# Edge sums in blocks of 512 rows, and memory attention run together with the tropical layer, by groups of four graphs

### Which function is being tuned?

```python
x = x + L0_gnn(ln(x), adj)        # 1 masked attention with an MLP
x = x + L0_ffn(ln(x), edge_index) # 2 524288 edges between any two of 8192 tokens, gates 4 experts
x = x + L1_gnn(ln(x), adj)        # 3 graph layer g1
x = x + L1_ffn(ln(x))             # 4 tropical layer
x = x + L2_gnn(ln(x), adj)        # 5 graph layer g2
x = x + L2_ffn(ln(x))             # 6 six routed experts
x = x + L3_gnn(ln(x), adj)        # 7 graph layer g3
x = x + L3_ffn(ln(x))             # 8 memory attention

# 2, the part over the edges: sums over the edges by their target
ee = exp(e - e_max[dst])
denom = segment_sum(ee, dst); agg = segment_sum(h[src] * alpha, dst)
# 4, per token, 512 outputs: max over 128 sums, then 8 lines above and 8 below, gate, and a product
t = max(xx[:, None, :] + Wt[None, :, :], axis=-1) + bt
trop = s * max(t * sl_cvx + of_cvx) + (1 - s) * min(t * sl_ccv + of_ccv)
out = (g * trop + (1 - g) * gelu(xf @ Wc + bc)) @ Wd + bd
# 8, per token and head: the 16 best of 16384 keys (product keys), rows of two tables mixed
# by a softmax, then causal attention within one graph (512 tokens, 8 heads)
k = einsum('bnhk,bnhkd->bnhd', kv_scores, keys_table[ind])
v = einsum('bnhk,bnhkd->bnhd', kv_scores, values_table[ind])
```

### What was edited?

The edge sums use 4 blocks of 512 low rows and 16 high places: a column of edges is now 8 products of 128x128 with 320 columns in place of 16 with 160. VectorE's spread doubles, is_low is half as wide and moves from VectorE to ScalarE as two activations (Abs, Relu), and all of the look-up one-hots go to VectorE. After block 3 the kernel goes by groups of four graphs: the tropical layer of group 0 alone, then for each group blocks 5 to 7, and then one program with memory attention of this group and the tropical layer of the next (the last group has memory attention alone). In it the 512 units of the tropical layer are dealt out evenly over the 32 rounds of each of 18 slots (one tile of memory attention each, one slot ahead and one behind). A round gathers 4 tokens in place of 8, the ring keeps 4 rounds, spread of the tropical layer has 2 buffers in place of 4, and loops in this stage are written out in full. The no-operations behind waits are gone there.

```diff
     @contextmanager
+    def group(self, first, count):
+
+        whole = self.x, self.mean, self.rstd
+        tiles = slice(first * TILES, (first + count) * TILES)
+        self.x, self.mean, self.rstd = self.x[:, tiles, :], self.mean[:, tiles], self.rstd[:, tiles]
+        self.graphs, self.tiles = count, count * TILES
+        yield
+        self.x, self.mean, self.rstd = whole
+        self.graphs, self.tiles = GRAPHS, ALL_TILES
+
...
-    COLS = HIGH * F
+    NEAR = 512
+    NEAR_BLOCKS, FAR = NEAR // P, TOKENS // NEAR
+    COLS = FAR * F
     SPLITS = 3
     PARTS, KEPT_BITS = 2, 12
     TOGETHER = 4
-    BY_ACT = 3
     HALF = BATCH // 2
     WIDE = HALF * P
     GROUP = 512
     GROUPS = WIDE // GROUP
     STACKED = SPLITS * HIGH * HEADS
-    PER_BANK = 3
     F16, F32R = mybir.dt.float16, mybir.dt.float32r
...
-                            for b in range(BLOCKS - BY_ACT):
+                            for b in range(BLOCKS):
...
                             for c in which:
-                                r = c % RING
-
-                                dve.wait_ge(s_sum, START + m * BATCH + c + 1)
-                                dve.nop(nofuse=True)
                                 if c % TOGETHER == 0:
+                                    dve.wait_ge(s_sum, START + m * BATCH + c)
+                                    dve.nop(nofuse=True)
                                     for q in range(PARTS):
                                         dve.tensor_tensor(
                                             spread[c // TOGETHER % 2][:, q, :, :, :],
-                                            parts[k][:, q, c:c + TOGETHER, :].unsqueeze(2).to_broadcast([P, TOGETHER, HIGH, F]),
-                                            is_high[k][:, c:c + TOGETHER, :].unsqueeze(3).to_broadcast([P, TOGETHER, HIGH, F]),
+                                            parts[k][:, q, c:c + TOGETHER, :].unsqueeze(2).to_broadcast([P, TOGETHER, FAR, F]),
+                                            is_high[k][:, c:c + TOGETHER, :].unsqueeze(3).to_broadcast([P, TOGETHER, FAR, F]),
                                             ALU.mult).then_inc(s_spread, 1)
-                                dve.tensor_scalar(is_low[r][:, :], numbers[:, :], low_f[k][:, c:c + 1], None,
-                                                  ALU.is_equal).then_inc(s_hot, 1)
...
+                        def columns(m, k, which):
+                            if which.start == 0:
+                                act.wait_ge(s_ishigh, START + m * 2 + 1)
                                 act.nop(nofuse=True)
-                            act.wait_ge(s_got, START + (m * 2 + half) * GROUPS)
-                            act.nop(nofuse=True)
-                            base = (m * 2 + half) * BY_ACT
-                            for j in range(BY_ACT):
-                                b = BLOCKS - BY_ACT + j
-                                r = (half * BY_ACT + j) % 2
-                                if not (isinstance(m, int) and base + j < 2):
-                                    act.wait_ge(s_turned_too, START + base + j - 1)
+                            for c in which:
+                                r = c % RING
+                                if not (isinstance(m, int) and m == 0 and c < 2):
+                                    act.wait_ge(s_hot, START + m * BATCH + c - 1)
                                     act.nop(nofuse=True)
-                                act.activation(apart[r][:, :], low_row[k][:, half * WIDE:(half + 1) * WIDE], ACT.Abs,
-                                               bias=minus_lane[:, b:b + 1], scale=1.0).then_inc(s_apart, 1)
-                                act.wait_ge(s_apart, START + base + j + 1)
+                                act.activation(apart[c % 2][:, :], numbers[:, :], ACT.Abs, bias=minus_low[k][:, c:c + 1],
+                                               scale=1.0).then_inc(s_apart, 1)
+                                act.wait_ge(s_apart, START + m * BATCH + c + 1)
                                 act.nop(nofuse=True)
-                                act.activation(hot[half][:, b, :], apart[r][:, :], ACT.Relu, bias=one[:, :],
-                                               scale=-1.0).then_inc(s_turned_too, 1)
+                                act.wait_ge(s_sum, START + m * BATCH + c + 1)
+                                act.nop(nofuse=True)
+                                act.activation(is_low[r][:, :], apart[c % 2][:, :], ACT.Relu, bias=one[:, :],
+                                               scale=-1.0).then_inc(s_hot, 1)
...
-                                for b in range(BLOCKS):
+                                for b in range(NEAR_BLOCKS):
                                     for q in range(PARTS):
                                         last = pe.matmul(region(b), is_low[r][:, b * P:(b + 1) * P],
                                                          spread[c // TOGETHER % 2][:, q, c % TOGETHER, :, :
...
+def memory_and_tropical(core, io, heads, top, remembered, mapped):
...
+    GROUP, RING = 4, 4
+    ROUNDS = P // GROUP
...
+    RANK_AT = {1: 0, 2: 1, 4: 2, 5: 3, 9: 4, 12: 5, 15: 6, 18: 7}
+    FILL_AT = {0: 0, 3: 1, 7: 2, 14: 3}
+    CANDS_AT = {6: 0, 19: 1}
+    FINAL_AT = {7: 0, 10: 1, 13: 2, 16: 3, 20: 4, 21: 5, 23: 6, 24: 7}
+    WEIGH_AT, WEIGHED_AT, TURN_AT, ROWS_AT = 25, 26, 27, 28
+    NORM_AT, PROJECT_AT = 29, (30, 31)
+    QUERY_AT, VALUE_AT = (0, 1), (2, 3)
+    SCORE_AT = {4 + 3 * h: h for h in range(H)}
+    TOP_AT = {5 + 3 * h: h for h in range(H)}
+    TURNED_AT = {6 + 3 * h: h for h in range(H)}
+    PV_AT = {7 + 3 * h: h for h in range(H)}
+    ADD_AT = {8 + 3 * h: h for h in range(H)}
...
+    def schedule():
+
+        rounds = mem_rounds()
+        if not rounds:
+            return [(None, None, range(UNITS), range(CHUNKS * PIECES) if WALKS else ())]
+        first, last = 4, (NT + 1) * ROUNDS
+        plan, done = [], 0
+        for at, (slot, k) in enumerate(rounds):
+            due = UNITS * min(max(at + 1 - first, 0), last - first) // (last - first)
+            tail = range(k, k + 1) if WALKS and slot == NT else ()
+            plan.append((slot, k, range(done, due), tail))
+            done = due
+        return plan
...
-    AHEAD = 4
...
+    AHEAD = 2
...
+                def mem_round(slot, k):
+                    if slot >= 1:
+                        T = slot - 1
+                        if k in QUERY_AT:
+                            project_query(T, QUERY_AT.index(k))
+                        if k in VALUE_AT:
+                            weigh_values(T, VALUE_AT.index(k))
+                        if k in PV_AT:
+                            values(T, PV_AT[k])
+                        if k in SCORE_AT:
+                            scores(T, SCORE_AT[k])
+                        if k in TURNED_AT:
+                            turn_prob(T, TURNED_AT[k])
+                    if slot + 1 < NT:
...
+                def casts(n):
+                    w, d = n // D, n % D
+                    if w % PASSES == 0 and d % ROWS == 0:
+                        pe.wait_ge(s_stack[d // ROWS], START + (w // PASSES + 1) * (SPLITS * 16))
+                    row = choose[:, d % ROWS:d % ROWS + 1].to_broadcast([SPLITS * ROWS, P])
+                    for g in range(2):
+                        pe.wait_ge(s_spread, START + n * 2 + g + 1)
+                        pe.matmul(cast[g][:, :], row, stacked[:, d // ROWS, g * NODES:(g + 1) * NODES],
+                                  start=True, stop=True).then_inc(s_cast, 1)
...
+                def unit(n):
+                    w, s = n // D, trop_steps(n // D, n % D)
+                    casts(n)
+                    if s is not None and w:
+                        chunk_step(w, s)
+                        if w % 2 and w // 2 + 1 < N_PAIRS and s in TURN_STEPS:
+                            turn_tokens(w // 2 + 1, TURN_STEPS.index(s))
...
+                for slot, k, units, tail in schedule():
+                    if slot is not None:
+                        mem_round(slot, k)
+                    for n in units:
+                        unit(n)
+                    for s in tail:
+                        chunk_step(WALKS, s)
+                    if slot is not None and 0 <= slot < NT:
+                        mix_rows(slot, k)
+                if WALKS:
+                    put_out(WALKS * CHUNKS - 1)
...
                             elu=True, keep_neg=True)
         if wanted(4):
             with core.stage():
-                tropical_layer(core, io["wt"], io["trop_cols"], io["sl_cvx"], io["of_cvx"], io["sl_ccv"], io["of_ccv"],
-                               io["wc"], io["wg"], io["wd"], io["bd"])
-        if wanted(5):
-            with core.stage():
-                row_statistics(core, core.x)
-                graph_layer(core, "g2", io["adj"], io["g2_w"], io["g2_row"], io["g2_col"], slope=0.0, over_rows=False,
```

(103 more changed lines are left out.)

1525 lines of the change are left out of this document (636 added, 889 removed).

### Where does the old version spend its time?

The page is one execution under the profiler, slowest core; times in us unless marked ns, Lnnn a source line. Parts: engine busy times, 40 slices in busy tenths (PEclk is TensorE's granted clock), DMA queues, the critical chain, the costliest instruction groups (busy, mean ns, idle before and its releaser), DMA issues. The chain is left out here.

```text
span 30480.0 us, 478819 instructions
## 1 busy us (share of the span) xinstructions
PE 24418.7 (80%) x143247; PEld 20318.7 (67%) x143374; DVE 18931.8 (62%) x39102; ACT 8555.3 (28%) x12815; POOL 15229.1 (50%) x12500
## 2 busy tenths in 40 slices
PE   8989999999999994444444437578888989888888
PEld 6669999999999972111111114478888888888888
DVE  5557777777777745999999972444444444344443
ACT  2333333333333322455555542200000000000000
POOL 2147777777777721000000010167777777777776
PEclk9989999999999996555555556755555555555555
DMA  0011111111111100000000000033333333333333
GB/s 22 9 37 33 35 33 34 33 33 33 35 33 34 33 13 25 2 2 2 2 2 2 2 18 6 25 92 102 104 103 103 103 103 103 103 103 103 103 103 100
DMA packets 662954, 1497.58 MB, mean 49 GB/s; under 512 B 218918, under 2 KB 293800, under 8 KB 660906
## 3 DMA queue, kind: packets, MB, share of 16 engines
q0 software_dynamic: 524288, 1116.47, 15.3%
q1 hardware_dynamic: 137386, 365.99, 3.6%
HBM read 1468.39 MB, written 6.95 MB: 48 GB/s over the span
## 5 line engine op out<-in xcount | busy, mean ns | idle before, releaser
L2495 POOL DMA_INDIRECT f_ring<-in_table,f_rowsT x8192 | 8022.0, 979 | 2593.5 <-issue 2483.5
L1558 POOL DMA_INDIRECT f_from_src<-source_table,f_src_row x4096 | 6540.7, 1597 | 2647.4 <-DVE f_src_row L1601 1477.2
L1820 PE MATMUL bank<-f_spread,f_is_low 128*128 128x160 f32 x65536 | 7424.8, 276 | 0.0
L1820 PEld LDWEIGHTS bank<-f_spread,f_is_low 128*128 128x128 f32 x65536 | 7356.6, 192 | 0.0
L2952 PE MATMUL bank<-f_mix,f_ring 128*128 128x8 f32 x16384 | 4449.7, 345 | 803.7 <-DMA f_ring<-in_table,f_rowsT 801.6
L2146 DVE SCALAR_TENSOR_TENSOR f_acc<-f_spread,f_wt,f_acc 128x1024 f32<-128x1024 f32 x4064 | 4879.6, 1277 | 136.2 <-ACT f_spread L2254 136.2
L2952 PEld LDWEIGHTS bank<-f_mix,f_ring 128*128 128x128 f32 x16384 | 4244.6, 317 | 936.6 <-issue 931.3
L2043 PE MATMUL bank<-f_stacked,f_select 96*128 96x512 bf16 x4096 | 2178.6, 579 | 3036.7 <-ACT f_spread L2254 3007.9
L2953 PE MATMUL bank<-f_mix,f_ring 128*128 128x8 f32 x16384 | 4524.6, 350 | 0.0
L263 POOL TENSOR_SCALAR g_bias<-g_adj 128x2048 bf16<-128x2048 int32 x48 | 348.5, 7260 | 8287.0 <-DMA g_adj<-in_adj 7370.8
L2953 PEld LDWEIGHTS bank<-f_mix,f_ring 128*128 128x128 f32 x16384 | 4263.4, 318 | 0.0
(11 more groups left out here) (377 smaller groups left out, 26184.8 us busy)
## 6 DMA issues: line engine op xcount, KB each, us to landing
f_low_row<-dst_bits SPq DMA_DIRECT2D x256, 512.0 KB, 3.9
f_high_row<-dst_bits SPq DMA_DIRECT2D x256, 512.0 KB, 4.7
f_ring<-in_table,f_rowsT POOLq DMA_INDIRECT x8192
g_adj<-in_adj SPq DMA_DIRECT2D x64, 1024.0 KB, 5.2
f_from_src<-source_table,f_src_row POOLq DMA_INDIRECT x4096, 2.9
f_stacked<-f_parts SPq DMA_DIRECT2D x96, 64.0 KB, 2.0
out<-x_resident SPq DMA_DIRECT2D x1, 4096.0 KB, 15.9
f_src<-in_edges SPq DMA_DIRECT2D x1, 2048.0 KB, 8.2
```

The source lines that it names most:

```text
L1558: pool.indirect_dma_start(out=from_src[k][:, c, :], out_offset=None, in_=scratch[0][:, :], in_offset=bass.IndirectOffsetOnAxis(ap=src_row[ ...
L1820: last = pe.matmul(region(b), is_low[r][:, b * P:(b + 1) * P], spread[c // TOGETHER % 2][:, q, c % TOGETHER, :, :].rearrange("p h f -> p ( ...
L2495: pool.indirect_dma_start(out=ring[k % RING][:, j, :], out_offset=None, in_=table[:, :], in_offset=bass.IndirectOffsetOnAxis(ap=rowsT[b][: ...
```

### What were the times without the change?

| | |
|---|---|
| median of three | 30471.8 us (30462.75 to 30529.88) |
| profiled execution | 30481.91 us, span 30480.0 us |
| busy: PE, DVE | 24418.7 us (80%), 18931.8 us (62%) |
| busy: POOL, ACT | 15229.1 us (50%), 8555.3 us (28%) |
| instructions | 478819 |

### What was predicted before the run?

TensorE was taken to bind the edge loop before, with GpSimd close after; in joint programs GpSimd, TensorE and VectorE are all full. 30472 - 1400 - 2400 + 300 = 26,970, say 26,900 us, range 25,400 to 28,400.

### Did it help?

The edit saved 8.9% of the run time.

The kernel takes 27775.92 us (27726.18 to 27802.22, four runs) against 30483.58 us: a ratio of 0.9108, 95% interval 0.9089 to 0.9127. The stages follow one another, so the two traces can be set side by side.

| stage | before | after | difference |
|---|---|---|---|
| up to the edge loop | 1781 | 1781 | 0 |
| edge loop | 9250 | 8521 | -729 |
| rest of block 2, block 3 | 1089 | 1087 | -2 |
| tropical layer and memory attention | 5835 + 10709 = 16544 | 1528 + 3346 + 3344 + 3346 + 2809 = 14373 | -2171 |
| blocks 5 to 7 | 1816 | 507 + 513 + 508 + 510 = 2038 | +222 |

A forecast was written before the change was run, and what follows sets the result against it.

The forecast's parts named there:

- The main cause: Memory attention and tropical layer: joint program 3.35 ms where the parts took 2.65 + 1.5; three save about 2400 us.
- The joint program: Memory attention with tropical layer: 195 us a tile, from about 164 GpSimd, 184 TensorE, 165 VectorE; 3.35 ms in all.
- the two extra slots: Joint program: about 110 us for each of two slots beyond its tiles.
- engines taking their work in a fixed order: Joint program: all engines full, interleaving in order adds waits, so 195 us a tile was taken.
- The programs that run alone: Tropical layer alone for one group and memory attention alone for another: stay as they are.
- Blocks 5 to 7 in four parts: Blocks 5 to 7: more fills and loads give back about 300 us.
- The edge loop: Edge loop: 1.9 us a column, 4096 columns 7800 us in place of 9200, 1400 us saved.
- The estimate for TensorE: Edge loop: 320-column product 141 to 183 ns, eight 1.1 to 1.5 us, TensorE 1.6 to 1.95 us a column.
- The strongest other way: Whole kernel: edge loop saves nothing, joint programs' times add, plus extra slots and restaging: 30,800 us; chance of slower 0.06.

### Why was the prediction nearly right, and where it missed?

**The main cause, running memory attention and the tropical layer together: right.** With the two as separate programs, all else as changed, the kernel took 30798.49 us in place of 27775.92. So the overlap is worth 3023 us, 1008 for each of three joint programs, and it is the main cause of the gain: more than the whole of its 2708 us. The edge loop adds 729 us, and going by groups and the rewriting take the rest back. It works because the two had different limits: memory attention alone left VectorE idle more than half of the time (1142 of 2775 us busy), and the tropical layer alone used no GpSimd and less than half of TensorE.

**The joint program: 3.35 ms forecast, 3346 us measured, in part by luck.** A tile (128 gathers) was put at 195 us and takes 196 in the middle of the program, but 191 over all 16; the two extra slots were put at 220 us and take 285. The parts were off in both directions. TensorE was put at 184 us a tile and is busy 175 (1599 of 1800 us, in which 1170 gathers ran). VectorE was put at 165 and is busy 154; the schedule deals the tropical layer's units over 540 rounds, nearly 17 slots, and not over 16 tiles or all 18 slots. GpSimd was put at 164, its pace alone, but its gathers lengthen from about 0.98 to 1.11 us beside the tropical layer, which with the issue makes 179. Most of that comes from gathers that begin while VectorE runs the first maximum of a pair: 1493 ns on average. The forecast named TensorE as the fullest engine; the runs show GpSimd as the nearest bound. With the mixing products of the value rows left out a joint program fell from 3346 to 3179 us, with half of the tropical layer's maxima cut from 1024 to 128 columns to 3201 us, with both to 3137 us, and there GpSimd waited for TensorE only 1.2 of 1300 us, against 115.9 in the changed kernel. So 209 us of a joint program are gone once TensorE and VectorE have less to do. That they come from engines taking their work in a fixed order, as the forecast has it, fits the waits but no run changed the order.

**The programs that run alone: forecast as unchanged, 200 us dearer.** Memory attention of a group takes 2809 us where a quarter of the old stage is 2677, and the tropical layer of a group 1528 us where a quarter is 1459: each program fills and drains by itself. In the middle of it the pace is the old one, 1561 gathers in 2000 us against 1559; in the last program the first gather begins 97 us after its start, and the last ends some 90 us before its end. So these two stages together gave 2171 us, not 2400. Blocks 5 to 7 in four parts cost 222 us, not 300.

**The edge loop: this step failed by half.** The forecast was 1400 us saved, from 9200 to 7800; it was 729, from 9250 to 8521. The estimate for TensorE held: a product with 320 columns at 141 to 183 ns came to 168, and TensorE to 7306/4096 = 1.78 us a column of edges, inside 1.6 to 1.95. VectorE came to 1.43 us where 1.6 was forecast. What was mis-sized is GpSimd, and with it the 1.9 us a column that the loop was given. Its 1.60 us a gather and 0.28 us of issue (the time to the next gather) were read from the old trace and carried over. They became 1.745 and 0.325 us, 2.07 us a column, and that is the loop: 8521/4096 = 2.08. With half the gathers left out the loop took 7143 us. With all gathers kept and 7/8 of VectorE's one-hots left out it took 7081 us, and the gather 1.394 us. So the loop is bound by gathers, and those are held up by VectorE.

It is not VectorE's total that lengthened them: in the loop that fell from 6701 to 5877 us. The traces point to what VectorE runs when a gather begins. With nothing running, a gather took 0.946 us (1859 of 4096, none over 1.03). Before the change 506 gathers began during a spread of 0.82 us and took 1.43 us on average, 247 us over 0.946 in all. After it 813 began during a spread of 1.48 us and took 2.30 us, 1103 us over. The gathers that began during a one-hot or the masking instruction just before them (`f_masked`), 1003 and 949 of them, exceeded 0.946 us each by 2349 us in all before and 2166 after, so three more one-hots of eight made them no dearer. The median of 0.947 us was in the old trace, beside the mean of 1.60; the gap between them was the warning.

The Trainium skill's page "SBUF — State Buffer", section "Who interferes with whom", says that `tensor_scalar` in a two-port mode, where it was issued first, locks GpSimd out for the whole instruction, and that a DMA issued by GpSimd can be starved of time to write its descriptors. The one-hots are `tensor_scalar`, and the 435 gathers that began during one took 3.48 us on average, which agrees; in which mode they ran, no trace here shows. The same section says that `tensor_tensor` with both inputs in SBUF contends with GpSimd's reads, and takes it, as inferred, that it leaves descriptor generation alone. Here the gathers that began during a spread, a `tensor_tensor` with both inputs in SBUF, took 2.30 us, and with seven eighths of the one-hots gone still 2.30 us (1346 gathers); the measurement decides.

**The sum.** 26,900 us was forecast, 25,400 to 28,400 as the range, and 27,776 us measured. Of the 876 us between, 671 are the edge loop's, 229 those of the tropical layer and memory attention; 78 went the other way in blocks 5 to 7, and 70 were rounded off in the forecast; the 16 left over lie between one execution and another. Errors of both signs met, and the stated range was wide enough for the edge loop's.

**The strongest other way, 30,800 us, did not come.** It needed scatter products that cost by streamed columns, twice the old 113 ns; they cost 168. It also needed joint programs in which the times add, 4354 us; they took 3346.

### What carries over to other kernels?

Two stages with different binding engines are worth running in one program, and its length is near the largest of the engines' sums, each taken as it is beside the others: here 179 us of a tile's 196. When VectorE works beside a GpSimd gather, compare the gather's median with its mean (0.947 and 1.6 us here) before carrying the mean over, and look at which instruction of VectorE runs when a gather begins. Doubling the length of one such instruction cost more here than taking 2910 us of another kind off VectorE gave back. To test whether an instruction holds gathers, shorten the one that they begin under, and not the one behind it. Splitting a stage costs its fill and drain each time, 70 to 130 us a program here.

### What did the runs show of the hardware that was not expected?

- Short waits cost TensorE twice. In the edge loop the granted clock was 1.00 while TensorE was nearly always busy (9226 of 9250 us before the change, and 6780 of 7143 with half the gathers). It was 0.91 on average when TensorE waited for each batch (7306 of 8521): of that loop 1512 us were granted half the clock and the rest all of it, and the same product took 168 in place of 151 ns.
- A gather was held only where an instruction of VectorE was already running when it began. In the edge loop after the change none of the 1859 others took more than 1.03 us, and before it 506 gathers beside spreads that all started after them took 0.944 us on average, 0.958 at most. A held one mostly ended 0.82 us after the end of such an instruction, but some were held through several that followed, as the 6.79 us of one through four spreads.
- A gather of memory attention took 0.95 us alone and 1.91 us when it began 0.2 us into the first of two maxima of VectorE (`scalar_tensor_tensor`, 1.28 us each). With the second maximum narrowed to 128 columns it took the same.
